# A selective scan: products written in place in the states' buffer, and exponentials in four buffers, two of them in SBUF

### What does this kernel compute?

```python
def step(h, inp):
    d_t, B_t, C_t, x_t = inp
    dA = jnp.exp(d_t[..., None] * A)
    h = h * dA + d_t[..., None] * B_t[:, None, :] * x_t[..., None]
    y_t = jnp.sum(h * C_t[:, None, :], axis=-1)
    return (h, y_t)
_, ys = lax.scan(step, h0, (dl, Bl, Cl, xt))
...
x = _layernorm(x + mamba(x))
x = _layernorm(x + experts(x))      # top 2 of 8
```

### What does the change do?

The four product buffers are gone. Products of rows 0 and 1 go into `first_dbu` (two rows); those of rows 2 to 7 are written straight into the row of `hst` that the scan then overwrites. The SBUF that this frees holds `decay_sb`, two more buffers for exponentials: of each four steps the first two have their exponentials in PSUM and the other two in SBUF. ScalarE may run four exponentials ahead where it was two. GpSimd waits at rows 0 and 1 for the scans of these rows one state before, and at row 2 for TensorE to have turned the state two before. The order of the pieces is the same. In the halved sequence exponentials stay in PSUM, and products use the two new buffers in turn.

```diff
-        dbu = [sb(f"dbu{s}", [P, L]) for s in range(4)]
+        first_dbu = sb("first_dbu", [P, 2, L])
+        decay_sb = sb("decay_sb", [P, 2, L])
+        half_dbu = [buf[:, k, :] for buf in (first_dbu, decay_sb) for k in range(2)]
...
             if halved:
-                return dA[step // 2 % 2][:, step % 2 * HL:(step % 2 + 1) * HL]
-            return dA[step % 2][:, :]
+                return dA[:, step // 2 % 2, step % 2 * HL:(step % 2 + 1) * HL]
+            return (decay_sb if step // 2 % 2 else dA)[:, step % 2, :]
+
+        def dbu_row(n, j):
+
+            return first_dbu[:, j, :] if j < 2 else hst[n % 2][:, j, :]
...
-                scans = max(step - 2, -1) if halved else step - 1
+                scans = max(step - 2, -1) if halved else step - 3
...
-                if not (w.seg is SEG_PRO and step < 2) and not (halved and step % 2):
+                if not (w.seg is SEG_PRO and step < 4) and not (halved and step % 2):
...
-                        if not (w.seg is SEG_PRO and n == 0 and j < 4):
-                            pool.wait_ge(scan_done, w.b * (NS * ND) + (n * ND + j - 3))
-                        nc.gpsimd.tensor_tensor(dbu[j % 4][:, :], u[w.odd][:, j, :], Bbc[n % 2][:, :], ALU.mult).then_inc(dbu_done, 1)
+                        if j < 2 and not (w.seg is SEG_PRO and n == 0):
+                            pool.wait_ge(scan_done, w.b * (NS * ND) + ((n - 1) * ND + j + 1))
+                        if j == 2 and not (w.seg is SEG_PRO and n < 2):
+                            pool.wait_ge(hT_done, w.b * (NS * NH) + (n - 1) * NH)
+                        nc.gpsimd.tensor_tensor(dbu_row(n, j), u[w.odd][:, j, :], Bbc[n % 2][:, :], ALU.mult).then_inc(dbu_done, 1)
...
-                        if not (first and n < 2):
+                        if j == 0 and not (first and n < 2):
                             dve.wait_ge(hT_done, w.b * (NS * NH) + (n - 1) * NH)
-                        nc.vector.tensor_tensor_scan(hst[n % 2][:, j, :], dA[j % 2][:, :], dbu[j % 4][:, :], 0.0, ALU.mult, ALU.add).then_inc(scan_done, 1)
+                        nc.vector.tensor_tensor_scan(hst[n % 2][:, j, :], decay_of(step, False), dbu_row(n, j), 0.0, ALU.mult, ALU.add).then_inc(scan_done, 1)
```

More of the change, by code:

```diff
@@ L648, in decay_of @@
             if halved:
-                return dA[step // 2 % 2][:, step % 2 * HL:(step % 2 + 1) * HL]
-            return dA[step % 2][:, :]
-        dA = [ctx.enter_context(nc.psum_tensor(f"dA{s}", [P, L], F32)) for s in range(2)]
+                return dA[:, step // 2 % 2, step % 2 * HL:(step % 2 + 1) * HL]
+            return (decay_sb if step // 2 % 2 else dA)[:, step % 2, :]
+        def dbu_row(n, j):
+            return first_dbu[:, j, :] if j < 2 else hst[n % 2][:, j, :]
+        dA = ctx.enter_context(nc.psum_tensor("dA", [P, 2, L], F32))
         hTp = [ctx.enter_context(nc.psum_tensor(f"hTp{s}", [P, DI], F32)) for s in range(2)]
@@ L764, in turned_slot @@
         def turned_slot(w, slot, half):
-            return dA[slot][:, :] if w.seg is SEG_LAST else hTp[slot][:, half * 512:(half + 1) * 512]
+            return dA[:, slot, :] if w.seg is SEG_LAST else hTp[slot][:, half * 512:(half + 1) * 512]
         NCONST = 9
@@ L1513, in period @@
                             pool.wait_ge(u_ready, w.b * ND + (j + 2))
-                        pool.wait_ge(scan_done, w.b * (NS * ND) + (k - 3 if k < 4 else 2 * k - 6))
-                        nc.gpsimd.tensor_tensor(dbu[k % 4][:, :].rearrange("p (k t) -> p k t", k=2), u[w.odd][:, j:j + 2, cols],
+                        pool.wait_ge(scan_done, w.b * (NS * ND) + (k // 2 * 6 - 6 if k < 4 else 2 * k - 6))
+                        nc.gpsimd.tensor_tensor(half_dbu[k % 4].rearrange("p (k t) -> p k t", k=2), u[w.odd][:, j:j + 2, cols],
                                                 Bbc[n % 2][:, cols].unsqueeze(1).broadcast_to((P, 2, HL)), ALU.mult).then_inc(dbu_done, 1)
@@ L1718, in period @@
                         dve.wait_ge(hT_done, w.b * (NS * NH) + (n - 1) * (NH if n < 2 else PAIR))
-                        nc.vector.tensor_tensor_scan(hst[n % 2][:, j, start:stop], decay_of(step, True), dbu[step // 2 % 4][:, step % 2 * HL:(step % 2 + 1) * HL],
+                        nc.vector.tensor_tensor_scan(hst[n % 2][:, j, start:stop], decay_of(step, True), half_dbu[step // 2 % 4][:, step % 2 * HL:(step % 2 + 1) * HL],
                                                      hst[n % 2][:, j, kept:kept + 1] if c else 0.0, ALU.mult, ALU.add).then_inc(scan_done, 1)
```

### What does the profiler show before the change?

How to read it: one execution, slowest core, us unless ns; L and a number is a source line. 1 busy time by engine, 2 the same in 40 slices (tenths; PEclk the granted TensorE clock), 3 DMA queues, 4 the chain that set the end, 5 groups by cost and what they waited for, 6 DMA issues and landing times.

```text
span 2324.6 us, 30122 instructions
## 1 busy us (share of the span) xinstructions
PE 2053.7 (88%) x8604; PEld 1206.9 (52%) x8604; DVE 2102.9 (90%) x2369; ACT 1518.4 (65%) x2748; POOL 1802.4 (78%) x1448
## 2 busy tenths in 40 slices
PE   8795779897989989899898998899898998779998
PEld 3444555555545555555555555455555555555443
DVE  5899999999999999999999999999999999899833
ACT  5757855785577765778567774778566785555411
POOL 2959997798887888879887889879888797685402
PEclk9997889898999999999999999999999999779999
DMA  5311041357543584446753576446743467575613
GB/s 171 112 42 68 19 132 59 118 187 255 158 117 137 196 285 121 127 150 227 258 127 98 180 268 207 114 152 202 273 126 109 155 226 265 138 229 178 195 68 81
DMA packets 205315, 367.94 MB, mean 158 GB/s; under 512 B 28472, under 2 KB 34744, under 8 KB 205152
## 3 DMA queue, kind: packets, MB, share of 16 engines
q1 hardware_dynamic: 186032, 331.54, 42.7%
q0 software_dynamic: 12544, 29.37, 6.0%
q10 hardware_dynamic: 6576, 5.11, 1.0%
HBM read 287.05 MB, written 78.91 MB: 157 GB/s over the span
## 4 chain that ended last, share of the span: by engine, by line
DVE 26%; PE 26%; POOL 23%; issue 12%; DMA 6%; ACT 4%; SPq 2%; DVEq 0%; POOLq 0%; ACTq 0%
PE bank L1044 18%; POOL dbu L1507 14%; DVE hst L1711 11%; DVE y L1541 6%; PE hTp L1058 5%; DVE u L1570 3%; POOL u L1495 3%; POOL delta L1492 3%; DVE hst L1719 3%; DMA zs<-sorted_tokens 2%; DMA ysb<-sorted_results,place 1%; DMA Bbc<-b_scratch 1%; POOL zs L1474 1%; ACT dA L1410 1%; POOL u L1466 1%
## 5 line engine op out<-in xcount | busy, mean ns | idle before, releaser
L1507 POOL TENSOR_TENSOR dbu<-u,Bbc 128x512 f32<-128x512 f32 x896 | 1144.6, 1313 | 192.9 <-DVE hst L1711 185.1
L1711 DVE TENSOR_TENSOR_SCAN hst<-dA,dbu 128x512 f32<-128x512 f32 x896 | 1053.2, 1209 | 22.0 <-ACT dA L1410 17.3
L1410 ACT ACTIVATE dA<-delta,negA 128x512 f32<-128x512 f32 (+1 forms) x1152 | 723.7, 639 | 450.4 <-DVE hst L1711 359.0
L1058 PE MATMUL hTp<-ident,hst 128*128 128x128 f32 x4096 | 561.1, 288 | 135.6 <-DVE y L1541 40.0
L1058 PEld LDWEIGHTS hTp<-ident,hst 128*128 128x128 f32 x4096 | 494.1, 149 | 356.5 <-issue 133.1
L1541 DVE SCALAR_TENSOR_TENSOR y<-hTp,Ct,y 128x1024 f32<-128x1024 f32 x512 | 647.4, 1265 | 30.5 <-PE hTp L1058 29.2
L1044 PE MATMUL bank<-wslot,hidT 128*128 128x512 f32 x512 | 244.4, 613 | 23.4 <-ACT zs L1348 17.1
L1044 PE MATMUL bank<-delta,tokT 128*128 128x512 f32 x480 | 223.9, 603 | 1.7 <-issue 1.0
L1044 PE MATMUL bank<-wslot,tokT 128*128 128x512 f32 x464 | 218.6, 601 | 5.9 <-ACT ysb L1391 3.5
L1515 POOL TENSOR_TENSOR dbu<-u,Bbc 128x512 f32<-128x512 f32 x128 | 162.8, 1310 | 74.1 <-DVE hst L1719 50.4
L1044 PE MATMUL bank<-hidT,wslot 128*128 128x512 f32 x384 | 187.8, 633 | 9.7 <-DVE u L1570 7.0
(11 more groups left out here) (151 smaller groups left out, 2480.5 us busy)
## 6 DMA issues: line engine op xcount, KB each, us to landing
wslot<-in_w_expT SPq DMA_DIRECT2D x85, 1024.0 KB, 6.3
Bbc<-b_scratch SPq DMA_DIRECT2D x113, 256.0 KB, 3.6
zs<-sorted_tokens SPq DMA_DIRECT2D x105, 256.0 KB, 3.8
sorted_results<-ysb SPq DMA_DIRECT2D x105, 256.0 KB, 6.0
wslot<-in_w_inT SPq DMA_DIRECT2D x26, 1024.0 KB, 5.4
res<-in_w_expT SPq DMA_DIRECT2D x18, 1024.0 KB, 6.0
gate_scratch<-zs SPq DMA_DIRECT2D x64, 256.0 KB, 2.1
delta<-in_w_outT SPq DMA_DIRECT2D x14, 1024.0 KB, 10.4
```

Of the source, the lines that this page charges most:

```text
L1058: mm = nc.tensor.transpose(hTp[q % 2][:, tok(j)], hst[n % 2][:, j, start:start + P], ident[:, :])
L1410: nc.scalar.activation(decay_of(step, halved), delta[w.odd][:, j, cols], ACT.Exp, scale=negA[:, j, n:n + 1]).then_inc(exp_done, 1)
L1507: nc.gpsimd.tensor_tensor(dbu[j % 4][:, :], u[w.odd][:, j, :], Bbc[n % 2][:, :], ALU.mult).then_inc(dbu_done, 1)
L1711: nc.vector.tensor_tensor_scan(hst[n % 2][:, j, :], dA[j % 2][:, :], dbu[j % 4][:, :], 0.0, ALU.mult, ALU.add).then_inc(scan_done, 1)
```

### How long did it take before?

| | |
|---|---|
| time, median of 3 runs | 2329.9 us (2325.55 to 2331.84) |
| the profiled execution's own time | 2326.37 us |
| its span | 2324.6 us |
| TensorE (PE) busy | 2053.7 us, 88% |
| VectorE (DVE) busy | 2102.9 us, 90% |
| ScalarE (ACT) busy | 1518.4 us, 65% |
| GpSimd (POOL) busy | 1802.4 us, 78% |
| mean granted TensorE clock | 0.943 of full speed |

### What was expected?

VectorE was taken to set the pace, with its changed scans and GpSimd shutting each other out: each sequence grows from about 280 to 316 us, or 304 at least. Seven full sequences add 170 to 260 us, giving 2580 us, 2470 to 2700.

### Faster or slower?

The edit cost 13.3% of the run time.

The changed kernel takes 2638.0 us (median of 5 runs, 2635.62 to 2643.59) against 2329.9 us before: ratio 1.1333, 95% interval 1.130 to 1.1365, so 308 us slower. The profiled execution took 2643.59 us, its span is 2641.8 us.

The account below looks back on a forecast made before the run.

Parts of the forecast that it names:

- one addition in the trace before: Addition into delta, all tensors in SBUF: 0.68 us alone, 1.36 under a GpSimd product, read as waiting for its end.
- The wait per scan: Scans of rows 2, 3, 6 and 7, both operands in SBUF: each waits about 0.8 us for GpSimd.
- GpSimd is almost always in a product: In the loop, GpSimd was taken to be almost always in a product of 1.31 us.
- deeper buffers: More exponential buffers can give back little: 17.3 us of waiting for exponentials in all.
- the sum on VectorE: Per sequence of about 280 us: 265 us busy plus 64 waits of about 0.8 us makes 316 us.
- GpSimd's side: Per sequence: 239 us busy plus 64 x 1.21 = 77 us shut out, 316 us; 304 without indirect transfers, perfectly packed.
- The rival: Scans of two SBUF operands run beside GpSimd undisturbed, waits for exponentials go: 2312 us; faster 0.04, same 0.02.

### Why was the prediction right, and what it mis-sized?

**The main cause.** Half of the scans now read both operands from SBUF, and such a scan and a GpSimd tensor instruction, which reads SBUF, do not run side by side. These scans went from 1.209 to 2.026 us; 448 x 0.817 = 366 us of waiting on VectorE, which was busy for 90% of the span before and 93% after. With the products in place but all exponentials in PSUM the kernel took 2321.5 us (0.9972 of before); with those exponentials in SBUF and the products where they were, 2573.4 us; with all exponentials in SBUF, 2949.1 us. Shorter GpSimd products, with the scans untouched, brought these scans from 1.82 to 1.45 us, so they wait for GpSimd and are not slow in themselves. TensorE's mean granted clock was lower too, 0.909 of full speed against 0.943, but VectorE waited less for TensorE than before (95 us against 123), so the clock does not explain the loss.

The Trainium skill, "SBUF — State Buffer", "Who interferes with whom", states that a VectorE instruction with two SBUF inputs contends with a GpSimd instruction that reads SBUF, and that one with at most one SBUF input, outside VectorE's two-port performance modes, does not. The traces agree: 1.20 us with one operand in PSUM, 2.03 us with both in SBUF.

**Right: direction and mechanism.** The forecast was slower, 2580 us within 2470 to 2700, from one addition in the trace before that took 1.36 us beside GpSimd and 0.68 alone. It took 2638.0 us. The wait per scan, given as about 0.8 us, measured 0.82.

**Right in size, partly by luck.** The 0.8 us was thought of as waiting for one GpSimd instruction. Only 241 of the 366 us are of that kind: 341 scans waited for one GpSimd instruction and 11 for two. The rest is 22 scans of over 4 us that waited through three to eight of them. Had these 22 not waited, the mean wait would have been 241/448 = 0.54 us. That GpSimd is almost always in a product was also read too strongly: products took 1144.6 us of the 1848 from the first to the last scan before, 62%.

**Missed: what deeper buffers do.** The prediction credited deeper buffers with at most 17.3 us, VectorE's waiting for exponentials. That gain came, 17.3 to 4.5 us, but the longer lead of the products cost more. Written in place, they let GpSimd run further ahead, so it hardly stops for the scans any more, and in some stretches a waiting scan found no pause to get in. Holding GpSimd to four steps ahead again took the changed kernel from 2638.0 to 2577.0 us. By itself the longer lead costs nothing: with the same lead and all exponentials in PSUM the kernel took 2321.5 us.

**Mis-sized: the sum on VectorE.** The sum let each of seven full sequences grow by 36 us, about 250 us; measured were 308. Its waits were about right (7 x 64 x 0.8 = 358 us against 366). The term that was off is VectorE's slack. The sum let the waits fill all 15 us that VectorE was idle in a stretch of 280, that is 105 us over seven; its idle time fell by only 46 us over the whole span (221.7 to 175.8). A full sequence took 264 us before, not 280: (1917.3 - 68.9)/7 from the first to the last scan; after, (2240.4 - 69.7)/7 = 310. This slip cost little: scaled to 264 us, the same sum gives a growth of 37 us.

**Mis-sized: GpSimd's side.** The scans were to shut GpSimd out for 77 us a sequence, 542 us in seven, and GpSimd was to be busy without a gap. Its busy time, which holds such waits, grew by 2135.2 - 1802.4 = 333 us. It gave up pauses: waiting on scans before products in the full sequences was 185.1 us before and 10.9 after. In two stretches of 280 us after the change it was still idle for 40 to 49 us, VectorE for 6 to 9. But the chain of work that ended last runs through GpSimd for 35% of the span and through VectorE for 31% (23% and 26% before), so it is not shown that VectorE alone set the end.

**The rival.** That such scans run beside GpSimd undisturbed, with 2312 us, did not come true, not even for the 74 of 448 scans that took no more than 1.25 us. Of these, 47 met no GpSimd tensor instruction. Every one that began under the other 27 ended 1.05 us or more after the scan did, nearly all of them stretched by the wait.

### What carries over to other kernels?

Before an operand of a VectorE instruction is moved from PSUM to SBUF, count its other SBUF inputs. With a second one the scans here took turns with GpSimd's tensor instructions, and both paid: a scan of 1.21 us waited 0.82 us on average, a product of 1.31 us grew by 0.27 to 0.29. Such waiting is inside the durations, so compare mean, median and maximum of the same instruction before and after, not the idle time. A deeper buffer that removes one engine's pauses can take away the gaps in which the other gets its turn; here that was 61 us.

### What was not expected?

The two engines do not always take turns. A waiting scan was held up through as many as eight GpSimd instructions, 10.9 us for one scan of 1.2. All 22 long waits of the changed kernel began within 6.4 us of an indirect transfer issued by GpSimd; 32 of the other 426 scans had one in the 10 us before them. With GpSimd held to four steps ahead there were nine such waits, and ten with the products in their old buffers, all within 4.2 us of such a transfer. In these stretches GpSimd's instructions take their usual time one after another, about 1.26 us each, while elsewhere, near 1014 us, the same kind of instruction let the scan go first and took 2.18 us.

The trace of the changed kernel shows when such a scan gets in. In 37 cases GpSimd, when the waiting began, had not paused for more than 0.06 us since its last indirect transfer, or was still issuing it. All 37 scans, the 22 long ones among them, got in only where GpSimd paused. Of the other 337 waiting scans, 293 got in without such a pause. Why the turn is not given after an indirect transfer was not settled; holding back GpSimd's lead made the long waits fewer and shorter.
